# Output projection summed in three groups of channel tiles, and y closed in two halves of time

### What is the reference?

```
dt = softplus(dt_r @ W_dt + b)                   # (T, DI), DI = 1024
h  = h * exp(dt * A) + (dt * u) * B_t            # 16 states per channel, step by step over T
y  = sum_n h_n * C_n + u * D_param
y  = y * silu(z)
x_ssm = y @ W_out                                # (T, 1024) @ (1024, 512)
out = x + gate * x_ssm
```

### What does the change do?

The output projection is summed in three groups: channels 0 to 3 (A jobs), channels 4 and 5 (MIDDLE = 6), channels 6 and 7. For time tiles 2 and 3 the middle group is a job, M2 and M3, behind channel 6, added into x by VectorE at k = 2 and 3 of channel 7. For tiles 0 and 1 channels 4 and 5 go into the job banks behind units k = 4 and 5 of channel 7 and stay there; channel 6 and 7 are added to them. The last group of tile 2 is summed in dtu's bank, free once the last multiply by B is done, and that of tile 3 in bankA's first bank, free once unit 62 is scanned. A0 and A1 both stand behind channel 4 now, A2 and A3 behind channel 5. The closing of y runs twice over 256 times, and the products of channel 7 for tiles 0 and 1 wait for the first half alone.

```diff
--- before.py
+++ after.py
@@ -161,15 +161,15 @@
 
 
         FIRST = ["P", "Z0", "D1", "Z1"]
-        BEHIND = [["Z2"], ["Z3"], ["Z4", "Z5"], ["Z6", "Z7"], ["A0"], ["A1", "A2"], ["A3"], []]
+        BEHIND = [["Z2"], ["Z3"], ["Z4", "Z5"], ["Z6", "Z7"], ["A0", "A1"], ["A2", "A3"], ["M2", "M3"], []]
         D_AT, LAST_O = 4, ["B0", "B1"]
         number = {n: k for k, n in enumerate(FIRST + [n for c in range(CT) for n in ([f"D{c + 2}"] if c + 2 < CT else []) + BEHIND[c]] + LAST_O)}
-        HALF = 4
+        HALF, MIDDLE = 4, 6
 
         SILU_Z = {(1, 6): range(0, 3), (3, 7): range(3, 6), (4, 7): range(6, CT)}
 
         def products(name):
-            return {"P": CT, "Z": DT, "D": 1, "A": HALF, "B": CT - HALF}[name[0]]
+            return {"P": CT, "Z": DT, "D": 1, "A": HALF, "M": MIDDLE - HALF}[name[0]]
 
         def bank_of(name):
             return ybank if name == "D0" else jobbank[number[name] % 2]
@@ -180,7 +180,7 @@
             return filled[number[name] % 2], number[name] // 2 + 1
 
         def o_bank(t):
-            return bank_of(LAST_O[t]) if t < 2 else bankA[:, t - 2, :]
+            return bank_of(LAST_O[t]) if t < 2 else dtu if t == 2 else bankA[:, 0, :]
 
         def silu_done(c):
             return S["sz_done"], 1 if c < 3 else 2 if c < 6 else 3
@@ -192,9 +192,10 @@
 
 
         SOFTPLUS_AT, ADD_DT_AT = 2, 3
-        EVACUATE_Z_AT, ADD_O_AT = (5, 6), (5, 6)
+        EVACUATE_Z_AT, ADD_O_AT, ADD_MIDDLE_AT = (5, 6), (5, 6), (2, 3)
         FINISH_AT, GATE_Y_AT = 3, [7] + [4] * (CT - 1)
         FOLD_AT = 1
+        LATE_O_AT = (4, 5)
         SCAN_FIRST = 5
 
         LAST = CT * UN - 1
@@ -388,11 +389,11 @@
                     elif name[0] == "D":
                         c = int(name[1])
                         mm = pe.matmul(out, w_dt[:, c * P:(c + 1) * P], xd[0:R, :], **ends)
-                    elif name[0] == "A":
-                        t = int(name[1])
-                        pe.wait_ge(S["gate_folded"], k + 1)
-                        pe.wait_ge(S["y_done"], k + 1)
-                        mm = pe.matmul(out, uy[:, k, t * P:(t + 1) * P], w_out[:, k, :], **ends)
+                    elif name[0] in "AM":
+                        t, c = int(name[1]), k + (HALF if name[0] == "M" else 0)
+                        pe.wait_ge(S["gate_folded"], c + 1)
+                        pe.wait_ge(S["y_done"], c + 1)
+                        mm = pe.matmul(out, uy[:, c, t * P:(t + 1) * P], w_out[:, c, :], **ends)
                     else:
                         c = int(name[1])
                         mm = pe.matmul(out, w_inz[:, k, c * P:(c + 1) * P], xmT[:, k, :], **ends)
@@ -444,10 +445,10 @@
             run("Z0", [3])
             run("Z1", range(DT))
 
-            def late_o(t, c, bank):
+            def late_o(t, c):
                 pe.wait_ge(S["gate_folded"], c + 1)
-                pe.wait_ge(S["y_done"], c + 1)
-                return pe.matmul(bank, uy[:, c, t * P:(t + 1) * P], w_out[:, c, :], start=(c == HALF), stop=(c == CT - 1))
+                pe.wait_ge(S["y_done"], c + 1 if c < CT - 1 else CT + t // 2)
+                return pe.matmul(o_bank(t), uy[:, c, t * P:(t + 1) * P], w_out[:, c, :], start=(c == (HALF if t < 2 else MIDDLE)), stop=(c == CT - 1))
 
             for c in range(CT):
                 for k in range(UN):
@@ -456,6 +457,11 @@
                         pe.wait_ge(S["y_raw"], c)
                     elif k == 0:
                         pe.wait_ge(*is_evacuated("D0"))
+                    if u == LAST - 1:
+                        for t in (0, 1):
+                            late_o(t, MIDDLE)
+                        pe.wait_ge(S["bx_done"], LAST + 1)
+                        late_o(2, MIDDLE)
                     if u < LAST:
                         pe.wait_ge(S["hc_done"], u + 1)
                         for n in range(NU):
@@ -464,19 +470,18 @@
                         mm.then_inc(S["reduced"], 1)
                     if k == D_AT and c + 2 < CT:
                         run(f"D{c + 2}", [0])
+                    if c == CT - 1 and k in LATE_O_AT:
+                        t = LATE_O_AT.index(k)
+                        pe.wait_ge(evacuated[number[LAST_O[t]] % 2], number[LAST_O[t]] // 2)
+                        for o in range(HALF, MIDDLE):
+                            late_o(t, o)
                 for name in BEHIND[c]:
                     run(name, range(products(name)))
 
-            for name in LAST_O:
-                pe.wait_ge(evacuated[number[name] % 2], number[name] // 2)
-                for c in range(HALF, CT - 1):
-                    late_o(int(name[1]), c, bank_of(name))
             pe.wait_ge(S["scanned"], LAST)
-            for t in (2, 3):
-                for c in range(HALF, CT - 1):
-                    late_o(t, c, bankA[:, t - 2, :])
-            for t in range(TT):
-                late_o(t, CT - 1, o_bank(t)).then_inc(S["o_mm"], 1)
+            late_o(3, MIDDLE)
+            for t in range(TT):
+                late_o(t, CT - 1).then_inc(S["o_mm"], 1)
 
         @block.scalar
         def _(act):
@@ -842,6 +847,8 @@
                     if c and k in ADD_O_AT:
                         for name in [n for n in BEHIND[c - 1] if n[0] == "A"][ADD_O_AT.index(k):][:1]:
                             add_o(name)
+                    if c == CT - 1 and k in ADD_MIDDLE_AT:
+                        add_o(BEHIND[c - 1][ADD_MIDDLE_AT.index(k)])
                     if u < SCAN_FIRST:
                         pass
                     elif k < UN - 1:
@@ -856,20 +863,22 @@
                     if u < SCAN_FIRST:
                         times_b(0, k + 1)
 
-            w = work[LAST % WR]
             dve.wait_ge(S["scanned"], LAST + 1)
-            dve.tensor_tensor(w, w, c_bc[:, N - NU:N, :], ALU.mult).then_inc(S["hc_last"], 1)
-            dve.wait_ge(S["hc_last"], 1)
-            dve.tensor_tensor(w[:, 0, :], w[:, 0, :], w[:, 1, :], ALU.add).then_inc(S["hc_last"], 1)
-            dve.wait_ge(S["hc_last"], 2)
-            dve.scalar_tensor_tensor(uy[:, CT - 1, :], uy[:, CT - 1, :], column("d_par", CT - 1), w[:, 0, :], ALU.mult, ALU.add).then_inc(S["hc_last"], 1)
-            dve.wait_ge(S["hc_last"], 3)
-            dve.wait_ge(S["reduced"], LAST)
-            dve.tensor_tensor(uy[:, CT - 1, :], uy[:, CT - 1, :], ybank, ALU.add).then_inc(S["y_raw"], 1)
-            dve.wait_ge(S["y_raw"], CT)
             dve.wait_ge(S["y_done"], CT - 1)
             dve.wait_ge(*silu_done(CT - 1))
-            dve.tensor_tensor(uy[:, CT - 1, :], uy[:, CT - 1, :], sz[:, CT - 1, :], ALU.mult).then_inc(S["y_done"], 1)
+            for half in range(2):
+                ts = slice(half * T // 2, (half + 1) * T // 2)
+                w, y = work[LAST % WR][:, :, ts], uy[:, CT - 1, ts]
+                dve.tensor_tensor(w, w, c_bc[:, N - NU:N, ts], ALU.mult).then_inc(S["hc_last"], 1)
+                dve.wait_ge(S["hc_last"], 3 * half + 1)
+                dve.tensor_tensor(w[:, 0, :], w[:, 0, :], w[:, 1, :], ALU.add).then_inc(S["hc_last"], 1)
+                dve.wait_ge(S["hc_last"], 3 * half + 2)
+                dve.scalar_tensor_tensor(y, y, column("d_par", CT - 1), w[:, 0, :], ALU.mult, ALU.add).then_inc(S["hc_last"], 1)
+                dve.wait_ge(S["hc_last"], 3 * half + 3)
+                dve.wait_ge(S["reduced"], LAST)
+                dve.tensor_tensor(y, y, ybank[:, ts], ALU.add).then_inc(S["y_raw"], 1)
+                dve.wait_ge(S["y_raw"], CT + half)
+                dve.tensor_tensor(y, y, sz[:, CT - 1, ts], ALU.mult).then_inc(S["y_done"], 1)
             for t in range(TT):
                 dve.wait_ge(S["o_mm"], t + 1)
                 dve.tensor_tensor(x_sb[:, t, :], o_bank(t), x_sb[:, t, :], ALU.add).then_inc(S["o_done"], 1)
```

### Where does the old version spend its time?

The page is one execution under the profiler, slowest core; times in us unless marked ns, Lnnn a source line. Parts: engine busy times, 40 slices in busy tenths (PEclk is TensorE's granted clock), DMA queues, the critical chain, the costliest instruction groups (busy, mean ns, idle before and its releaser), DMA issues.

```text
span 400.1 us, 2777 instructions; the slowest of 8 cores (391.3 to 400.1 us)
## 1 busy us (share of the span) xinstructions
PE 306.4 (77%) x880; PEld 161.1 (40%) x880; DVE 355.1 (89%) x349; ACT 163.1 (41%) x240; POOL 239.7 (60%) x136
## 2 busy tenths in 40 slices
PE   6689379575699997576986668978867969667786
PEld 5457268564577742122322223324323324222242
DVE  5788987879949949989999999999999999999942
ACT  1223033363034346524584536476466345233200
POOL 3661994529300002676787897888878967877710
PEclk9698959988969999987999999999998999998999
DMA  7999999970000009980000000000000000000002
GB/s 175 256 308 225 344 323 303 286 220 0 2 1 1 0 8 174 296 265 0 0 0 0 2 1 0 0 0 1 0 0 2 0 0 0 0 0 1 2 0 105
DMA packets 12126, 33.00 MB, mean 82 GB/s; under 512 B 1776, under 2 KB 1904, under 8 KB 12112
## 3 DMA queue, kind: packets, MB, share of 16 engines
q1 hardware_dynamic: 12112, 32.83, 28.5%
HBM read 31.71 MB, written 1.11 MB: 82 GB/s over the span
## 4 chain that ended last, share of the span: by engine, by line
DVE 39%; issue 22%; PE 20%; DMA 8%; ACT 4%; POOL 4%; SPq 3%; DVEq 0%; ACTq 0%; POOLq 0%
DVE arena L855 15%; DVE arena L811 13%; PE bankA L288 6%; DMA arena<-bc_d 5%; PE bankA L280 3%; DVE arena L633 3%; DMA arena<-in_wk 3%; SPq L257 2%; ACT bankA L589 2%; POOL wq_lo L899 2%; PE bankA L450 2%; PE bankB L387 2%; PE bankB L450 2%; DVE sT_lo L646 2%; POOL wk_lo L899 1%
## 5 line engine op out<-in xcount | busy, mean ns | idle before, releaser
L948 POOL TENSOR_TENSOR arena<-arena 128x1024 f32<-128x1024 f32 x63 | 150.9, 2395 | 93.8 <-DVE arena L855 90.5
L462 PE MATMUL bankB<-arena,ident 128*128 128x512 f32 x252 | 127.5, 643 | 56.8 <-POOL arena L948 47.9
L855 DVE TENSOR_TENSOR_SCAN arena<-bankA,arena 128x1024 f32<-128x1024 f32 x64 | 145.7, 2278 | 0.1
L589 ACT ACTIVATE bankA<-arena,neg_a 128x511 f32<-128x511 f32 x128 | 83.1, 681 | 108.0 <-DVE arena L855 107.7
L462 PEld LDWEIGHTS bankB<-arena,ident 128*128 128x128 f32 x252 | 46.7, 199 | 136.3 <-POOL arena L948 79.7
L811 DVE TENSOR_TENSOR arena<-bankB,arena 128x1024 f32<-128x1024 f32 x64 | 77.1, 1204 | 2.3 <-DMA arena<-bc_d 2.0
L633 DVE SCALAR_TENSOR_TENSOR arena<-arena 128x1024 f32<-128x1024 f32 x16 | 29.1, 1851 | 1.9 <-issue 1.9
L398 PE MATMUL bankB<-arena,w_inz 128*128 128x512 f32 x64 | 29.3, 600 | 0.9 <-ACT arena L546 0.9
L771 DVE SCALAR_TENSOR_TENSOR arena<-bankA,cols,arena 128x511 f32<-128x511 f32 (+2 forms) x24 | 17.9, 748 | 4.3 <-ACT arena L537 3.7
L888 POOL TENSOR_TENSOR rstd<-mv,minus_half 128x1 f32<-128x1 f32 x12 | 8.0, 666 | 19.8 <-DVE mv L622 19.8
L398 PEld LDWEIGHTS bankB<-arena,w_inz 128*128 128x128 f32 x64 | 12.3, 194 | 17.5 <-issue 15.9
(11 more groups left out here) (150 smaller groups left out, 457.1 us busy)
## 6 DMA issues: line engine op xcount, KB each, us to landing
arena<-bc_d SPq DMA_DIRECT2D x14, 512.0 KB, 14.7
arena<-in_w_emb SPq DMA_DIRECT2D x4, 1024.0 KB, 22.9
arena<-in_w_ada SPq DMA_DIRECT2D x4, 1024.0 KB, 26.2
w_inx<-in_w_inx SPq DMA_DIRECT2D x1, 2048.0 KB, 25.5
arena<-in_w_gate SPq DMA_DIRECT2D x1, 2048.0 KB, 25.6
w_inz<-in_w_inz SPq DMA_DIRECT2D x1, 2048.0 KB, 13.3
arena<-in_w_out SPq DMA_DIRECT2D x1, 2048.0 KB, 13.0
arena<-in_x SPq DMA_DIRECT2D x4, 256.0 KB, 4.3
```

The lines of the kernel that those rows point to most:

```text
L462: mm = pe.matmul(ybank, ident[:, :], work[u % WR][:, n, :], start=(k == 0 and n == 0), stop=(u in (LAST - 1, c * UN + UN - 1) and n == NU ...
L589: e = act.activation(dA[u % len(dA)][:, n, 1:T], dt[:, c % DTS, 1:T], ACT.Exp, scale=neg_a[:, s:s + 1])
L855: dve.tensor_tensor_scan(w, dA[u % len(dA)].rearrange("p n t -> p (n t)"), w, 0.0, ALU.mult, ALU.add).then_inc(S["scanned"], 1)
L948: pool.tensor_tensor(work[u % WR], work[u % WR], c_bc[:, NU * k:NU * (k + 1), :], ALU.mult).then_inc(S["hc_done"], 1)
```

### What were the times without the change?

| | us |
|---|---|
| median of 3 runs | 402.42 (400.68 to 402.61) |
| profiled execution, its own time | 401.88 |
| its span, slowest core (5) | 400.1 |
| spans of the other cores | 391.3 to 400.0 |

### What happened to the run time?

Faster: a run takes 1.0% less time than it did.

The changed kernel takes 397.12 us (median of 10 runs, 395.70 to 400.19) against 401.04 us for the kernel before (10 runs). The ratio is 0.990, 95% interval 0.987 to 0.993. A ratio leaves out the runs in which a whole die of four cores was longer at a lower granted clock, while medians are of all runs. The change takes 3.9 us off where 3.6 were forecast. The time itself, 397.12 us, is 1.7 us under the forecast of 398.8 and only 0.1 us above the lower end of the range (397.0). Of these 1.7 us the kernel before gives 1.4, as its median fell from 402.42 us in three runs to 401.04 in ten.

The account below looks back on a forecast made before the run. VectorE was taken to bound the scans and TensorE the end. The end's -3.98 us plus 0.33 for stores gave -3.65 us, 398.2 for the profiled execution, 398.8 us against the 402.42 median; range 397.0 to 401.2.

Parts of the forecast that it names:

- What bounds: VectorE sets the pace in the scan stage; behind the last scan TensorE does, with 32 bare records, 13.7 us.
- Parts 1 and 2: Channels 4 to 7: products moved ahead, sixteen records behind channel 4 costing nothing; two more VectorE adds, 0.60 us each, +1.20 us.
- Part 3: TensorE's new end: no gap from unit 61's reduction; unit 62's, queued behind ten records, ends about 387.2.
- Part 4: Closing of y in halves: 0.42 us per half-size operation, 0.49 with a scalar; last add 3.98 us earlier, halves losing 0.4.
- the undivided end: With y in one piece, y ready at 388.7, eight records until 392.45, last add at 393.2 against 393.64 in halves.
- Part 5: Final output stores: each takes 0.83 us of the queues, so the last is held 0.33 us; lower bound nothing.
- The wait for M2: Rival before unit 59's multiply: margin 0.36 us; at the lower clock VectorE waits 1.4 to 1.8 us; chance 0.10.
- the sum: Over the whole kernel: -3.98 + 0.33 = -3.65 us, the end's gain less the stores' hold.
- The lower clock in the tail: Rival in TensorE's last 18 records: 1.2 GHz dips lose 1.7 us (400.5) or 3.4 us (402.2); chance 0.08.
- this slack: Spare 0.84 us ahead of unit 60's reduction, which must be gone for the slower case, 406.5 us, chance 0.04.

Follow-up runs that it names:

- the six profiles: Profiles with M2 behind unit 55: the change twice, y in one piece, two last steps in halves, reduction first with and without halves; 11 of 48 cores wait.
- the repeat: The unaltered change measured again on the same chip as the reordered kernel, against the kernel before: ratio 0.991, 95% interval 0.987 to 0.995, median 396.30 us.
- the run with halves alone: Kernel before with only y's closing in two halves, products as before: loop 83.17 us, end 16.73 or 16.74 us on five cores, up to 19.18.
- The two kernels without the middle jobs: The change without M2, M3 and their adds: one omits those products (end 11.52 to 12.16 us), one sums them at the end (13.65 to 14.15).
- the reordered kernel: The change plus M2 behind unit 54, tile 0 and 1 products moved, last reduction earlier, y in one piece; 0.982 of the kernel before, 392.72 us.

### Where the prediction was right, and where it missed

**What bounds.** VectorE in the loop, TensorE behind it. Putting the reduction first leaves the loop alone and moves the end by 1.29 us.

**Parts 1 and 2.** The sixteen records behind channel 4 cost VectorE nothing (298.29 and no idle time), and two adds cost 1.19 us against 1.20. Leaving out two adds gave 83.16 us back.

**Part 3.** The end was to be 11.56 us and is 11.52. The reduction's end and VectorE's wait are within 0.1 us of the working. TensorE's pauses before its last pairs differ by up to 0.15 us. That unit 62's reduction stands late in the queue was named, and putting it first was worth 1.29 us.

**Part 4.** The half-size operations took 0.42 us, the end taken of the bounds, and 0.48. That the halves lose was right in sign and too large: 0.18 us, not 0.4. The mis-sized term is the undivided end: 11.1 us behind the last scan were counted, and it is 11.35. The reduction ended 0.10 us later than counted, which the halved form shares and makes up later. Between add and multiply 0.03 us were taken where the row shows 0.10. Another 0.06 us lies between y and the last add.

The rule on small tiles in the Trainium skill, "VectorE: DVE Perf Modes", section on the TRN2 errata, holds here for the size of the fixed cost (0.42 us for 256 elements, 0.69 for 512). It did not decide the case. The run with the last two steps halved has four small operations and is 0.6 us faster than y in one piece: TensorE starts on channel 7 6.33 us behind the last scan, and 6.95 us behind it with y in one piece.

**Part 5 failed.** The last store was to be held by 0.33 us. From the last add to the end of the span it is 2.45 us on core 2, and 2.48 before. The stores were issued at 0.69 to 0.86 us intervals and landed in 2.0 us each. The 0.83 us that I took from a window's rate as the time one store occupies the queues was therefore no bound at that spacing; the lower end, nothing, was right.

**The rivals.** The wait for M2 had 0.10, and it was there, on the slowest core of the profiled execution too, with 1.64 us where 1.4 to 1.8 was worked out. Its chance for a single core was rather 11 in 48 than the one in eight that the trace before showed, and in five of the six profiles at least one core had it. What failed is the step from "one core of eight" to its chance. In the first profile it cost the kernel only 0.9 us: without it core 0 (394.2 us, no wait) would have been the slowest, and core 2 (395.1 us) was. In the profile of the repeat core 4, with a wait of 1.78 us, was the slowest at 394.8, and 392.0 came next, so there the whole wait counted. That the total came out near the sum although this rival was there is in part luck. The lower clock in the tail had 0.08 and did not come behind the last scan: in the change, twice profiled, the end is 11.50 to 11.62 us on 16 cores, while before it reached 19.04 and in the run with halves alone 19.18. So on the cores that had such a dip before, the change gives back up to 2.3 us more. This was not in the sum, and it goes the other way than the wait for M2. That the two about cancel in the median is argued from these rows, not shown by a run of its own.

Just ahead of the tail the lower clock did come. The sixteen records behind TensorE's wait for y_raw took 8.83 us on core 2 (365.13, behind an idle time of 3.03 us), where sixteen at the full clock take 7.03 (298.29). On 15 of the 16 cores this batch was lengthened. On 14 of them it still ended 0.84 us or more ahead of unit 60's reduction (0.85 is the idle time in the row at 374.81), and on one it ran into it and cost the end 0.10 us. So it was also this slack, which the prediction had named, that spared the tail. The two kernels without the middle jobs, where TensorE was idle for 4.4 to 6.2 us ahead of this batch, ran out of it: on seven of their sixteen cores the end was 0.2 to 0.6 us longer.

In the reordered kernel tile 0's products cut the idle time to 1.9 or 2.0 us, and all eight cores ran the batch at the full clock (twelve records in 5.42 us, the row at 361.93). That agrees with the Trainium skill, "TensorE: Matmul & The Clock Gate", section on HAM oscillation, where idle gaps of TensorE bring the lower clock back, though the gaps in its example are waits for a DMA. It is one execution of a kernel with other changes too, so the cause is not isolated.

### What carries over to other kernels?

Where an engine that is idle in the loop becomes the bound behind it, move its work forward, and charge each piece with what it costs the loop's own bound (here 0.60 us per add, for 1.07 us at the end). Then look at the order of what remains: the last reduction, on which another engine waits, goes ahead of work that nobody waits for, and a part cut in two must not leave preparation behind the wait. A new wait with 0.36 us of margin on TensorE is no margin, since its clock moves. Here a place with 2.4 us was enough on all 16 cores.

### What was not expected of the hardware?

Whether TensorE's clock dips in one place of the loop differs from core to core and run to run, by a lot: in the profile of the change unit 55's reduction met a full clock on five cores (1.98 us) and 0.50 on three (3.78 us). Otherwise a kernel's loop was the same to 0.03 us on every core, and so was its end wherever no dip reached it. And four stores of 256 KB issued 2.56 us from first to last landed no later behind the last add than four issued in 2.91 us.
